# Joining stages of a graph and expert kernel: one queue reads the pair table, gates are spread by groups, and the dense layer's second bias is added in its expert stage

**Profiler page.** The page is one execution under the profiler, slowest core; times in us unless marked ns, Lnnn a source line. Parts: engine busy times, 40 slices in busy tenths (PEclk is TensorE's granted clock), DMA queues, the critical chain, the costliest instruction groups (busy, mean ns, idle before and its releaser), DMA issues. The chain is left out here.

```text
span 1502.6 us, 28327 instructions
## 1 busy us (share of the span) xinstructions
PE 1226.2 (82%) x7815; PEld 1042.7 (69%) x7815; DVE 694.8 (46%) x1897; ACT 327.9 (22%) x941; POOL 715.9 (48%) x701
## 2 busy tenths in 40 slices
PE   3936996898989898982599999999585729999937
PEld 3724684686878686881299989899454618999934
DVE  5652475434242423256433323333476664656527
ACT  1620110111121212020233223333113213333310
POOL 1057677777777777301145555555300005656520
PEclk9977896898999998965599999999877559999965
DMA  5075234333333333120368898787340215222436
GB/s 131 2 244 165 74 88 152 102 96 101 103 102 104 101 103 104 56 65 22 101 220 276 252 319 260 259 280 239 115 129 22 68 33 178 69 95 70 125 108 177
DMA packets 125539, 199.45 MB, mean 133 GB/s; under 512 B 18640, under 2 KB 79978, under 8 KB 125471
## 3 DMA queue, kind: packets, MB, share of 16 engines
q1 hardware_dynamic: 88291, 108.65, 23.1%
q0 software_dynamic: 32400, 83.51, 18.9%
q10 hardware_dynamic: 4780, 6.43, 1.6%
HBM read 166.51 MB, written 37.03 MB: 135 GB/s over the span
## 5 line engine op out<-in xcount | busy, mean ns | idle before, releaser
L626 POOL DMA_INDIRECT graph_rows<-scaled_nodes,src_idx x391 | 399.7, 1022 | 139.9 <-issue 117.9
L990 PE MATMUL graph_psum<-graph_hot,graph_rows 128*128 128x128 f32 x1568 | 204.1, 294 | 13.7 <-DVE graph_hot L715 9.3
L990 PEld LDWEIGHTS graph_psum<-graph_hot,graph_rows 128*128 128x128 f32 x1568 | 199.7, 209 | 21.3 <-DVE graph_hot L715 11.6
L1531 PE MATMUL graph_experts_psum<-graph_experts_xT,graph_experts_w1s 128*128 128x128 f32 x1360 | 168.6, 278 | 4.9 <-DMA graph_experts_w1s<-in_gnn_w 4.9
L1531 PEld LDWEIGHTS graph_experts_psum<-graph_experts_xT,graph_experts_w1s 128*128 128x128 f32 x1360 | 160.8, 194 | 6.3 <-DVE graph_experts_xT L1449 5.0
L1541 PE MATMUL graph_experts_psum<-graph_experts_w2s,graph_experts_hidden 128*128 128x256 f32 x672 | 159.0, 379 | 0.0
L1499 ACT ACTIVATE graph_experts_hidden<-graph_experts_psum,graph_experts_b1T 128x128 f32<-128x128 f32 x340 | 97.2, 369 | 222.0 <-PE graph_experts_psum L1531 222.0
L1423 POOL DMA_INDIRECT graph_pairs<-graph_experts_y,graph_experts_y_idx x84 | 85.3, 1015 | 125.6 <-DVE graph_experts_x_idx L1453 89.3
L1415 POOL DMA_INDIRECT graph_experts_x<-graph_tokens,graph_experts_x_idx x90 | 91.1, 1013 | 82.5 <-DVE graph_experts_x_idx L1453 56.3
L1541 PEld LDWEIGHTS graph_experts_psum<-graph_experts_w2s,graph_experts_hidden 128*128 128x128 f32 x672 | 121.3, 190 | 13.2 <-issue 0.2
L729 DVE TENSOR_SCALAR graph_base_bc<-graph_base_bc 128x1 f32<-128x1 f32 x49 | 7.5, 154 | 264.5 <-PE graph_psum L990 253.3
(11 more groups left out here) (452 smaller groups left out, 1612.9 us busy)
## 6 DMA issues: line engine op xcount, KB each, us to landing
graph_experts_w1s<-in_gnn_w SPq DMA_DIRECT2D x64, 512.0 KB
graph_experts_w2s<-in_gnn_w SPq DMA_DIRECT2D x64, 512.0 KB
graph_rows<-scaled_nodes,src_idx POOLq DMA_INDIRECT x391
graph_pairs<-graph_blank SPq DMA_DIRECT2D x1, 5600.0 KB
dense_experts_w1s<-in_ffn_W SPq DMA_DIRECT2D x8, 512.0 KB
dense_experts_w2s<-in_ffn_W SPq DMA_DIRECT2D x8, 512.0 KB
graph_combine_y<-graph_pairs SPq DMA_DIRECT2D x13, 224.0 KB
dense_combine_y<-dense_pairs SPq DMA_DIRECT2D x13, 224.0 KB
```

Source lines behind the costliest of these rows:

```text
L626: nc.gpsimd.indirect_dma_start(out=rows[:, GC * n + c, :], out_offset=None, in_=a.h_dram[:, :], in_offset=bass.IndirectOffsetOnAxis(ap=a.s ...
L990: done = nc.tensor.matmul(seg[:, c * W:(c + 1) * W], rows[:, GC * (g % RING) + e, c * 128:(c + 1) * 128], hot[:, e, :], start=e == 0, stop ...
L1531: done = nc.tensor.matmul(up_ps[v][:, j * W * B:(j + 1) * W * B], w1s[:, n, c, j * 128:(j + 1) * 128], xT[:, v, c, :], start=c == 0, stop= ...
```

**Timings so far.**

- median of 3 runs (lowest to highest): 1508.32 us (1504.49 to 1509.18)
- profiled execution, its own time / its span: 1504.28 us / 1502.6 us
- granted TensorE clock, mean: 0.863
- busy: PE / DVE / ACT / POOL: 82% / 46% / 22% / 48%
- graph joining stage, first instruction to the column mean: 1082.23 to 1130.15 us
- graph layer's joining: gates spread on DVE (L1594, L1595, L1597), three instructions: 1.83, 1.82 and 1.83 us
- dense expert stage: DVE copies of w1 (46) and w2 (45): 32.7 and 31.5 us
- dense expert stage: DVE copies of the result y (52), 128x256 from PSUM: 22.1 us
- dense joining stage, first instruction to the end of the span: 1453.65 to 1502.6 us
- dense joining: DVE first products (25) / second products (25) / group adds (5): 11.3 / 10.3 / 7.5 us
- group adds start, graph joining: 1101.03, 1107.20, 1114.31, 1119.97, 1125.64 us
- group adds start, dense joining: 1471.71, 1477.83, 1483.95, 1490.07, 1496.19 us
- dense joining: PE bias matmuls (50) / transposes (25), granted clock 0.50: 23.1 / 6.0 us

**Task.**

```python
# graph layer, per expert e and its tokens
h1 = gelu(buf @ w1[e] + b1[e]);  h2 = h1 @ w2[e] + b2[e]
core = zeros((N, D)).at[tok_s].add(g_s[:, None] * y_s)     # N=3125, D=256, E=64
y = x + core                                                # then a norm over the tokens
# dense layer
h = gelu(xf @ w1 + bb1);  y = h @ w2 + bb2                  # E=8
acc = acc + we[:, None] * y
x = x + dense_layer(layernorm(x))
```

**Change tried.** The table is read by SP alone in 13 pieces, each issued as two DMAs: the first five and the last five tiles one by one, the fifteen between in three pieces of five. The joining stage is split into two functions. The graph one keeps the bias on TensorE, but spreads the gates group by group, one group ahead, with two buffers for the transposed gates. The dense one has no bias, no gate spreading and no group add: it accumulates straight into the resident state. In return the dense expert stage loads b2 of each new expert onto all partitions (or copies it from the neighbouring buffer along with w2), and the copy of the result from PSUM becomes an addition with it.

```diff
-def run_experts(nc, name, r, q, experts, w1, w2, b1):
+def run_experts(nc, name, r, q, experts, w1, w2, b1, b2=None):
...
+        b2s = None if b2 is None else sb("b2s", [128, MU, D])
+        second = 16 if b2 is None else 32
...
+                    if b2 is not None:
+                        if not isinstance(m, int):
+                            sp.wait_ge(s["y_kept"], m + (3 - MU + reuse))
+                        sp.dma_start(b2s[:, n], b2[ds(e, 1)].rearrange("o d -> (o d)").partition_broadcast(128)).then_inc(w2_in[n], 16)
...
-                def keep_y(m, v, uses):
+                def keep_y(m, v, n, uses):
                     if uses is not None:
                         dve.wait_ge(y_stored[v], 16 * W * uses)
                     nc.vector.tensor_copy(y_idx[:, W * v:W * v + W], q.pair_of[:, ds(W * m, W)])
                     dve.wait_ge(s["down_ready"], m + 1 + MU)
-                    nc.vector.tensor_copy(y[:, v].rearrange("p w d -> p (w d)"), down_ps[v]).then_inc(s["y_kept"], 1)
-
-                def copy_weights(m, n, ready, w_in, ws, landed):
+                    if b2 is None:
+                        nc.vector.tensor_copy(y[:, v].rearrange("p w d -> p (w d)"), down_ps[v]).then_inc(s["y_kept"], 1)
+                    else:
+                        nc.vector.tensor_tensor(y[:, v], down_ps[v].rearrange("p (w d) -> p w d", w=W),
+                                                b2s[:, n].unsqueeze(1).broadcast_to([B, W, D]), ALU.add).then_inc(s["y_kept"], 1)
+
...
                         with dve.If(same(dve, m) == 1):
                             dve.wait_ge(ready, m + 1)
                             dve.wait_ge(w_in[(n - 1) % MU], landed)
-                            nc.vector.tensor_copy(ws[:, n], ws[:, (n - 1) % MU]).then_inc(w_in[n], 16)
+                            for ws in parts:
+                                nc.vector.tensor_copy(ws[:, n], ws[:, (n - 1) % MU]).then_inc(w_in[n], 16)
+                second_parts = (w2s,) if b2 is None else (w2s, b2s)
...
+PIECES = [(i, i + 1) for i in range(U)] + [(U * g, U * g + U) for g in range(1, NG - 1)] + [(i, i + 1) for i in range(NT - U, NT)]
+PIECE_OF = [n for n, (i0, i1) in enumerate(PIECES) for i in range(i0, i1)]
+
+
+def load_pairs(sp, y, pairs, y_in):
+
+    whole = pairs.rearrange("(i p n) d -> p i (n d)", p=T, n=2)
+    for n, (i0, i1) in enumerate(PIECES):
+        for p0, p1 in ((0, SPLIT), (SPLIT, T)):
+            sp.dma_start(y[p0:p1, i0:i1, :], whole[p0:p1, i0:i1, :]).then_inc(y_in[n], 16)
+
+
...
 def combine_graph(...):
...
-                for i in range(0, NT, 2):
-                    load_tile(sp, i)
-                if out is not None:
...
+                load_pairs(sp, y, q.pairs, y_in)
...
             @block.vector
             def _(dve):
-                nc.vector.tensor_tensor(q.logits[:], q.hot[0][:], gate_of(0), ALU.mult).then_inc(s["spread"], 1)
-                nc.vector.tensor_tensor(of_one[:], q.hot[1][:], gate_of(1), ALU.mult).then_inc(s["spread"], 1)
-                dve.wait_ge(s["spread"], 2)
-                nc.vector.tensor_tensor(q.logits[:], q.logits[:], of_one[:], ALU.add).then_inc(s["spread"], 1)
-                for g in range(NG):
+                def spread_gates(g):
                     at = slice(U * g, U * (g + 1))
+                    gate_of = lambda n: q.gates[:, at, n:n + 1].broadcast_to([T, U, E])
+                    nc.vector.tensor_tensor(q.logits[:, at, :], q.hot[0][:, at, :], gate_of(0), ALU.mult).then_inc(s["of_one"], 1)
+                    nc.vector.tensor_tensor(of_one[:, at, :], q.hot[1][:, at, :], gate_of(1), ALU.mult).then_inc(s["of_both"], 1)
+                    dve.wait_ge(s["of_one"], g + 1)
+                    dve.wait_ge(s["of_both"], g + 1)
+                    nc.vector.tensor_tensor(q.logits[:, at, :], q.logits[:, at, :], of_one[:, at, :], ALU.add).then_inc(s["spread"], 1)
+
...
+                spread_gates(0)
+                for g in range(NG):
+                    if g + 1 < NG:
+                        spread_gates(g + 1)
+                    join(g)
...
             def _(act):
-                for i in range(1, NT, 2):
-                    load_tile(act, i)
                 for g in range(NG):
                     act.wait_ge(s["gates_turned"], U * g + U)
-                    if g > 0:
-                        act.wait_ge(s["bias_ready"], U * g)
-                    for u in range(U):
-                        nc.scalar.activation(gatesT[:, u, :], turned[u], ACT.Copy).then_inc(s["gatesT_kept"], 1)
+                    if g > 1:
+                        act.wait_ge(s["bias_ready"], U * (g - 1))
+                    for u in range(U):
+                        nc.scalar.activation(gatesT[g % 2][:, u, :], turned[u], ACT.Copy).then_inc(s["gatesT_kept"], 1)
...
+                def turn(g):
+                    pe.wait_ge(s["spread"], g + 1)
+                    if g > 0:
+                        pe.wait_ge(s["gatesT_kept"], U * g)
+                    for u in range(U):
+                        nc.tensor.transpose(turned[u], q.logits[:, U * g + u, :], r.ident[0:T, 0:T]).then_inc(s["gates_turned"], 1)
...
+                turn(0)
                 pe.wait_ge(s["b2_in"], 16)
-                pe.wait_ge(s["spread"], 3)
...
                 for g in range(NG):
-                    if g > 0:
-                        pe.wait_ge(s["gatesT_kept"], U * g)
-                    for u in range(U):
-                        nc.tensor.transpose(turned[u], q.logits[:, U * g + u, :], r.ident[0:T, 0:T]).then_inc(s["gates_turned"], 1)
+                    if g + 1 < NG:
+                        turn(g + 1)
                     for u in range(U):
                         pe.wait_ge(s["gatesT_kept"], U * g + u + 1)
                         if g > 0:
                             pe.wait_ge(s["first"], U * (g - 1) + u + 1)
-                        nc.tensor.matmul(bias[u], gatesT[:, u, :], b2s[:], start=True, stop=True).then_inc(s["bias_ready"], 1)
-                    if out is None and g > 0:
+                        nc.tensor.matmul(bias[u], gatesT[g % 2][:, u, :], b2s[:], start=True, stop=True).then_inc(s["bias_ready"], 1)
+                    if g > 0:
                         sum_group(g - 1)
-                if out is None:
-                    sum_group(NG - 1)
-                    pe.wait_ge(s["summed"], 1)
-
+                sum_group(NG - 1)
+                pe.wait_ge(s["summed"], 1)
+
...
+def combine_dense(nc, name, r, q, out):
+
+    names = "first second out_stored" + "".join(f" y_in{n}" for n in range(len(PIECES)))
+    with phase(nc, name, names) as k:
+        s, sb = k.s, k.sb
+        y_in = [s[f"y_in{n}"] for n in range(len(PIECES))]
+        y = sb("y", [T, NT, 2 * D])
+        with nc.Block() as block:
+            @block.sync
+            def _(sp):
+                load_pairs(sp, y, q.pairs, y_in)
+                for g in range(NG):
+                    sp.wait_ge(s["second"], U * (g + 1))
+                    for p0, p1 in ((0, SPLIT), (SPLIT, T)):
+                        sp.dma_start(rows_of(out, g)[p0:p1], r.acc[p0:p1, U * g:U * (g + 1), :]).then_inc(s["out_stored"], 16)
+                sp.wait_ge(s["out_stored"], 32 * NG)
+
+            @block.vector
+            def _(dve):
+                for g in range(NG):
+                    for u in range(U):
+                        i = U * g + u
+                        dve.wait_ge(y_in[PIECE_OF[i]], 32)
+                        nc.vector.scalar_tensor_tensor(r.acc[:, i, :], y[:, i, 0:D], q.gates[:, i, 0:1], r.acc[:, i, :],
+                                                       ALU.mult, ALU.add).then_inc(s["first"], 1)
+                    for u in range(U):
+                        i = U * g + u
+                        dve.wait_ge(s["first"], i + 1)
+                        nc.vector.scalar_tensor_tensor(r.acc[:, i, :], y[:, i, D:2 * D], q.gates[:, i, 1:2], r.acc[:, i, :],
+                                                       ALU.mult, ALU.add).then_inc(s["second"], 1)
+                dve.wait_ge(s["second"], NT)
```

More of the change, by code:

```diff
@@ L1400, in _ @@
                 n = loop_steps(sp)
-                for w in (w1_in, w2_in):
+                for w, each in ((w1_in, 16), (w2_in, second)):
                     for u in range(MU):
-                        sp.wait_ge(w[u], 16 * n + (16 if u == 0 else 0))
+                        sp.wait_ge(w[u], each * n + (each if u == 0 else 0))
                 sp.sem_inc(s["passed"], 1)
@@ L1459, in keep_y, with copy_weights @@
                     dve.wait_ge(s["down_ready"], m + 1 + MU)
-                    nc.vector.tensor_copy(y[:, v].rearrange("p w d -> p (w d)"), down_ps[v]).then_inc(s["y_kept"], 1)
-                def copy_weights(m, n, ready, w_in, ws, landed):
+                    if b2 is None:
[3 more added lines that the diff above has]
+                                                b2s[:, n].unsqueeze(1).broadcast_to([B, W, D]), ALU.add).then_inc(s["y_kept"], 1)
```

(57 more changed lines are left out.)

**After the run.** New time over old: 0.9978, so close to no change.

| | before | after |
|---|---|---|
| median of 20 runs (lowest to highest) | 1506.24 us (1503.83 to 1509.43) | 1503.33 us (1498.69 to 1507.16) |
| profiled execution, its own time / its span | 1504.28 / 1502.6 us | 1506.06 / 1504.3 us |
| graph joining stage, first instruction to the column mean | 47.9 us | 54.9 us |
| norm and dense routing, up to the routing's first matmul (L1328) | 78.9 us | 80.2 us |
| L1328 to the last scatter of the dense experts | 232.3 us | 234.5 us |

The ratio after to before is 0.9978, with a 95% interval of 0.9968 to 0.9988: 2.9 us faster by the medians, where 18 were forecast. The stages tell where the time went: the dense joining gave 8.1 us, the graph joining took 7.0, the stretch of the dense experts 2.3 and the norm 1.3.

What follows compares the result with a forecast made beforehand. DMA was to bound the dense joining and VectorE the graph joining, with the expert stage free. Gains of 12.5 and 5.5 us, 18 off 1508.3, gave about 1490, set to 1489 for the profiled run's offset; range 1481 to 1497 us.

Steps and rivals of the forecast that it cites:

- the expert stage free: Dense expert stage: copying b2 adds 0.2 to 0.3 us, the addition under 0.1, within VectorE's 0.77 us wait per load.
- after the first group VectorE would be the bound: Graph joining: four groups of 5.65 us with three spreads of 1.1 us, ending at 1121.5 against 1127.1, 5.5 us gained.
- TensorE's low clock: Graph joining: at clock 0.50 TensorE needs 9.7 us a group and may hold the next group back if it rises late.
- The term of the dense joining stage: Dense joining: DMA becomes the bound, 9.6 MB at 295 GB/s or 32.5 us, ending near 1490 instead of 1502.6: 12.5 us gained.
- the bias chain: Dense joining before: gates copied late, then 6.12 us of transpose, copy and bias per group; the change removes it all.
- The estimate for VectorE: Dense expert stage: VectorE waited 0.77 us per load for TensorE; the b2 copy adds 0.2 to 0.3, the addition under 0.1.
- The risk that was named: Dense expert stage: copy and addition take 1.2 us per load, 22 us over 52 loads, ending near 1512; slower, chance 0.03.

**Why the prediction was wrong.**

The forecast was 1489 us, from a gain of 12.5 us in the dense joining stage and 5.5 in the graph one, with the expert stage free. The change brought 2.9 us (1506.24 to 1503.33).

**The main cause is an order of waits in the graph joining stage, which grew by 7.0 us (47.9 to 54.9) instead of shrinking by 5.5.** The forecast said that after the first group VectorE would be the bound, with 5.65 us a group and 1.1 for each spreading. This step failed. It added up VectorE's work and did not follow what stood in front of what on the two engines. TensorE's program has the transposes of group g+1 ahead of the biases of group g; those transposes need the gates of group g+1; and VectorE spreads them only behind the join of group g-1, its group add included. So the biases of a group can't start before the join of the group before has ended, though they need only its first products (whose places in PSUM they overwrite), and join, spreading, transposes and biases run one after another: 11.4 and 11.0 us from one group add to the next, with TensorE idle 5.55 us in the first of them. The low clock made this chain longer: TensorE was granted 0.50, that is 1.2 GHz, for the biases of the first three groups, and got 2.4 GHz only for those of the fourth, at 1119.7. The step from the third add to the fourth, in the same order with those biases at full clock, took 8.6 us.

The cause is shown by a run. With nothing changed but the spreading done two groups ahead of the join, the kernel took 1490.97 us (ratio to before 0.9907, against 0.9978) and the stage 44.0 us, with adds 6.9, 6.9, 5.7 and 5.5 us apart (5.5 for a group and 1.4 for a spreading, where 5.65 and 1.1 were forecast); this is close to the forecast 42.4 for the stage. In four profiled executions with the change's own order the stage took 54.6 to 56.1 us. With the old graph joining put back, the kernel took 1496.24 us (ratio 0.9946) and the stage 48.1 us: this half of the change made the kernel slower. The Trainium skill states the rule behind it in "PSUM — Partial Sum Buffer", section "Engine vs sequencer instructions": VectorE's queue is strictly first in, first out, and matmuls start and complete in program order. The trace agrees: the biases of group 1 start at 1097.87, right behind the transposes of group 2 (1096.69), though their own gates had been copied by 1087.5. The forecast had named TensorE's low clock as the danger to this stage. It lengthened the chain but did not make it: in the run with the spreading two ahead the same low clock lasted until about 1099, and behind the first group VectorE never waited for a bias. What it did cost there is the last column sum, which began after 3.04 us of idling on TensorE and took 4.63 us instead of the 2.42 of before; these 2.2 us are more than the 1.6 by which that stage misses the forecast.

**The term of the dense joining stage was too large: 8.1 us instead of 12.5.** In three other profiled executions of the same code it was 9.0 to 10.8 us, so the changed kernel's own profile shows the miss at its largest. The mechanism was right: the bias chain is gone, and the DMA engines are full while the table is read. But the sum took 295 GB/s from reads of single tiles by two queues, and the change reads fifteen of the 25 tiles in pieces of five, at 206 to 231 GB/s with the engines equally full (206 to 264 over four executions). Also a whole group waits for its piece: the third piece of five came at 1491.2, and two groups of products (8.0 us) and a store (5.0 us from the last product to the end) were still to come. Read tile by tile by the same queue, the rate with full engines was 253 to 266 GB/s, the stage 36.25 us against 38.1 to 40.9, and the kernel 1498.97 us (ratio 0.9957). The forecast for the stage, 36.4 us, is met by this form. A second queue does not bring the time back: with the same pieces on two queues the kernel took 1503.57 us. The Trainium skill says in "DMA: Bandwidth & Descriptors", section "Issuing engines are not separate DMA queues", that DMAs of several engines run on the same 16 DMA engines and that issuing from more of them saves only the issue time; in time the trace agrees, VectorE waiting 5.71 us for the first piece of five with two queues and 5.97 with one. The rates do not settle it: single tiles moved at 253 to 266 GB/s by one queue and at 289 to 302 by two in the kernel before, and the pieces on two queues, partly beside stores, at 246 to 289. So a part of the lower rate may belong to the single queue. Why a piece of five is slow for its bytes is open. It takes each partition's rows from five places 256,000 bytes apart where a tile is one contiguous block, but no run varied that distance and the size of the piece apart.

**The expert stage was forecast free and was not, by a small amount.** The estimate for VectorE held: copying b2 took 0.29 us per load, the addition 0.42 us like the copy that it replaced, and VectorE still waited for TensorE. What the trace shows besides lies with DMA: TensorE waited 0.4 us longer for the first gather, and in some executions the last w1 was late for it, by 1.7 us in the changed kernel's profile and not at all in three others. Which of the b2 work costs the time is not shown. Without the b2 work the stretch took 232.2 us, as before the change, against 233.2 to 234.9 with it. The time of the whole kernel does not resolve this.

**The sum.** Against the forecast, the two profiled executions show 12.5 us missing in the graph joining, 4.4 in the dense joining, 2.3 in the expert stretch and 1.3 in the norm, and 0.8 us came back from an earlier start: 19.7 us, where the medians miss by 15. The 1.3 us of the norm belong to that one execution, in which its first matmuls ran in part at the lower clock (14.1 us instead of 12.7); in three others with the same graph joining they took 12.7 us. With both faults mended, the spreading two ahead and the tiles read singly, the kernel took 1486.62 us, 1.3% below before. So the forecast described what the idea was worth, and not what this form of it does. The risk that was named, VectorE falling behind in the expert stage, did not occur.

**What to carry to other kernels.**

Where two engines hand work to each other in turns, write down for one group what stands in front of each instruction on its own engine, and follow the waits round: a prefetch of one step that stands behind the previous step's work, feeding an instruction that stands in front of this step's, is no prefetch. Adding up the busy time of the bounding engine sees none of this; one more step of distance was worth 11 to 12 us here, by a change of three lines. When DMA is to become the bound, take its rate from transfers of the same form and on the same queues as the new ones, and let the last pieces be small.

**What the runs showed of the hardware that was not expected.**

- The DMA share does not tell the rate. At shares of 1.01 to 1.09 the same 16 engines moved 206 to 231 GB/s in pieces of five tiles (up to 264 in other executions), 253 to 266 in single tiles, and 331 to 383 in 9 us near the end of that run, with the stores in flight. With the spreading mended as well, single tiles moved at 268 to 282 GB/s.
- The same code of the dense joining stage took between 38.1 and 40.9 us from one execution to the next, and the changed kernel's runs spread over 8.5 us (1498.69 to 1507.16), against 5.6 before.
- TensorE's clock rose to full in the changed graph joining (0.99 from 1105 to 1108) and fell back to 0.58 in the next 3 us, after TensorE had been busy for only 1.13 us of those three; in the run with the spreading two ahead TensorE was busy without a gap from 1084 to 1111, and the clock, once up at 1099, stayed there to the end of that stretch. The last column sum of the stage, the same ten matmuls each time, took 2.42 us in three executions where TensorE had idled 1.79 us before it, and 4.07, 3.37 and 4.63 us where it had idled 2.55, 3.04 and 3.04 us.
